# Latent attention block with a routed low-rank feed-forward: three re-orderings, of the bound's norm, of the last head's loads and of the last router

## What was changed

Four things are moved. In each head's list of projections nq stands behind two v groups and no longer behind three; ScalarE's and VectorE's parts of the bound stand two and three steps behind the step of nq, where they stood one and two. In the last head GpSimd issues U at the end of the diagonal steps of query group 2 and V at those of query group 3 (they were at groups 1 and 2). SyncE issues the three first residual loads only once the first attention load has landed. In the output stage the last chunk's 16 router matmuls go in front of its 16 U matmuls, in place of between them, with a semaphore of their own (rt_pe), and VectorE does the last but one chunk's router at the start of its step, in place of behind its first group.

```diff
--- before.py
+++ after.py
@@ -106,7 +106,7 @@
         "at_st1", "at_st2", "o_pe", "x2_ev", "at_in0",
         "at_in1", "ta_pe", "ta_ev", "xr_in0", "xr_in1", "xr_in2", "xr_in3",
         "xr_in4", "out_st0", "out_st1", "out_st2", "out_st3", "out_st4",
-        "l2_var", "l2_log", "l2_rstd", "h2_rdy", "t2_pe", "t2_ev", "hu_pe",
+        "l2_var", "l2_log", "l2_rstd", "h2_rdy", "t2_pe", "t2_ev", "hu_pe", "rt_pe",
         "m8_rdy", "re_act", "z_rdy", "zt_pe", "zt_ev", "out_pe", "out_ev",
         "awb_pe")
 
@@ -208,7 +208,7 @@
     qn = [("qn", h, t) for t in range(4)]
     v = [("v", h, t) for t in range(4)]
     nk, nq = [("nk", h, 0)], [("nq", h, 0)]
-    order = kn + qr + qn[:1] + nk + qn[1:] + v[:3] + nq + v[3:]
+    order = kn + qr + qn[:1] + nk + qn[1:] + v[:2] + nq + v[2:]
     size = {"kn": (4, 216), "qn": (12, 216), "qr": (12, 216), "v": (16, 57), "nk": (8, 110),
             "nq": (8, 110)}
     return [(kind, at, t, *size[kind]) for kind, at, t in order]
@@ -383,6 +383,7 @@
                             e.wait_ge(S[f"at_st{b}"], 16 * len(range(b, n + 1, NAT)))
                         for c in range(NA):
                             sync_load_at(e, c)
+                        e.wait_ge(S["at_in0"], 16)
                         for c in range(3):
                             sync_load_x(e, c)
             for b in range(NAT):
@@ -472,8 +473,8 @@
                         dg = B(A_P + 512 * (st % NP) + 128 * r, 128)
                         e.tensor_tensor(dg, dg, B(O_KEEP, 128), ALU.mult).then_inc(
                             S["mask_rdy"], 1)
-                    if h == NH - 1 and j == 4 * qg + 3 and qg < 3:
-                        pool_load_last(e, qg)
+                    if h == NH - 1 and j == 4 * qg + 3 and qg != 1:
+                        pool_load_last(e, max(0, qg - 1))
 
         def pool_load_last(e, part):
 
@@ -700,12 +701,26 @@
                     if c >= 1:
                         e.wait_ge(S["z_rdy"], c)
                     h2t = P_H2T + 2048 * (c % 2)
-                    for k in range(16):
-                        e.matmul(PB(6), B(h2t + 128 * k, 128), B(P_UA + 512 * k, 512),
-                                 start=(k == 0), stop=(k == 15), skip_group_check=True)
-                        m = e.matmul(PB(7, 0, NE), B(h2t + 128 * k, 128), B(P_WR + 32 * k, 32),
-                                     start=(k == 0), stop=(k == 15), skip_group_check=True)
+                    pe_up(e, c, h2t)
+
+        def pe_up(e, c, h2t):
+
+            for k in range(16):
+                if c == NTC - 1:
+                    pe_router(e, k, h2t)
+            for k in range(16):
+                m = e.matmul(PB(6), B(h2t + 128 * k, 128), B(P_UA + 512 * k, 512),
+                             start=(k == 0), stop=(k == 15), skip_group_check=True)
+                if k == 15:
                     m.then_inc(S["hu_pe"], 1)
+                if c < NTC - 1:
+                    pe_router(e, k, h2t)
+
+        def pe_router(e, k, h2t):
+            m = e.matmul(PB(7, 0, NE), B(h2t + 128 * k, 128), B(P_WR + 32 * k, 32),
+                         start=(k == 0), stop=(k == 15), skip_group_check=True)
+            if k == 15:
+                m.then_inc(S["rt_pe"], 1)
 
         def pe_proj(e, num, kind, whose, part, first, end, size):
 
@@ -876,7 +891,7 @@
                     for num, kind, whose, part, _, end, size in FILL[h][n]:
                         if end == size:
                             dve_proj(e, num, kind, whose, part)
-                    if h + 1 < NH and n == min(NQ_STEP[h] + 2, NS - 1):
+                    if h + 1 < NH and n == min(NQ_STEP[h] + 3, NS - 1):
                         dve_bias(e, h + 1)
                     if st >= 1:
                         dve_gen(e, st - 1)
@@ -899,10 +914,10 @@
 
         def dve_out_step(e, i):
 
-            if i == NTC + 1:
+            if NTC <= i <= NTC + 1:
                 dve_router(e, i - 2)
             for g in range(4):
-                if g == 1 and 2 <= i <= NTC:
+                if g == 1 and 2 <= i < NTC:
                     dve_router(e, i - 2)
                 if i < NTC:
                     if g == 0:
@@ -933,7 +948,7 @@
 
             scp = PB(7, 0, NE)
             m8, em, ga = F(F_RT, 8), F(F_RT + 32, 32), F(F_RT + 64, 32)
-            e.wait_ge(S["hu_pe"], c + 1)
+            e.wait_ge(S["rt_pe"], c + 1)
             e.max(m8, scp)
             e.drain()
             e.tensor_scalar_mul(ST(S_NEGM1), F(F_RT, 1), -1.0).then_inc(S["m8_rdy"], 1)
@@ -955,6 +970,7 @@
             e.tensor_scalar(ST(S_F0 + c % 3), ST(S_GA), 0.2, 0.9, ALU.mult, ALU.add)
             z = B(P_Z + 512 * (c % 2), 512).rearrange("p (s r) -> p s r", r=RK)
             hu = PB(6).rearrange("p (s r) -> p s r", r=RK)
+            e.wait_ge(S["hu_pe"], c + 1)
             e.tensor_tensor(z, hu, em.unsqueeze(2).to_broadcast([128, NE, RK]),
                             ALU.mult).then_inc(S["z_rdy"], 1)
 
@@ -1156,7 +1172,7 @@
                     o, w = 128 * r, 512 - 128 * r
                     e.activation(B(A_P + 512 * (st % NP) + o, w), PB(st % 2, o, w), ACT.Exp,
                                  bias=F(F_NB + h % 2, 1), scale=SCALE).then_inc(S["exp_act"], 1)
-                    if h + 1 < NH and n == min(NQ_STEP[h] + 1, NS - 1):
+                    if h + 1 < NH and n == min(NQ_STEP[h] + 2, NS - 1):
                         act_bound(e, h + 1)
                     if st == NS * (NH - 1) + AT_STEP + 1:
                         act_at_out(e, 0)
@@ -1193,7 +1209,7 @@
                 for half in range(2):
                     e.wait_ge(S["t2_pe"], 2 * c + half + 1)
                     if c >= 2:
-                        e.wait_ge(S["hu_pe"], c - 1)
+                        e.wait_ge(S["rt_pe"], c - 1)
                     e.activation(B(P_H2T + 2048 * (c % 2) + 1024 * half, 1024), PBH(4 + half),
                                  ACT.Copy).then_inc(S["t2_ev"], 1)
             if i >= 2:
```

## The program it belongs to

```python
# x: (8, 2048, 2048), 16 heads, nope 128, rope 64, v 128
def attn(h):                                   # h = layernorm(x)
    q  = rmsnorm(h @ q_a_w, q_a_ln_w) @ q_b_w              # 2048 -> 1536 -> 16 x 192
    kv_raw = h @ kv_a_w                                    # 2048 -> 512 + 16 x 64
    kv = rmsnorm(kv_raw[..., :512], kv_a_ln_w) @ kv_b_w    # 512 -> 16 x (128 + 128)
    k  = concat([kv[..., :128], k_rope], -1);  v = kv[..., 128:]
    probs = softmax(causal(q @ k.T / sqrt(192)))
    return (probs @ v) @ o_w

def ffn(h):                                    # h = layernorm(x)
    sc = h @ Wr.T                              # 32 slots, the top 2 are kept
    g  = softmax(sc) * top2_mask;  g = g / (g.sum() + 1e-8)
    hU = einsum('bth,shr->btsr', h, U)         # r = 16, so 512 columns
    out = einsum('bts,btsr,srh->bth', g, hU, V)
    return out * (0.9 + 0.2 * (g @ sigmoid(attr @ Wa[0])))

x = x + attn(layernorm(x));  x = x + ffn(layernorm(x))
```

## Where the time went without the edit

| | before |
|---|---|
| three timed runs | 1595.68, 1625.12, 1874.12 us |
| profiled execution | 1595.74 us |
| span of the slowest core in it | 1594.1 us (all cores 1587.4 to 1594.1) |
| granted TensorE clock, by core | 0.988 to 0.992 |
| PE busy | 1483.1 us (93%) |
| DVE, ACT, POOL busy | 657.2, 570.8, 236.9 us (41%, 36%, 15%) |
| the chain that ended last | PE 87%, DVE 3%, issue 3%, DMA 3%, ACT 2% |
| the 40 steps of one middle head | 48.6 us |

### One profiled run, no edit

The page is one execution under the profiler, slowest core; times in us unless marked ns, Lnnn a source line. Parts: engine busy times, 40 slices in busy tenths (PEclk is TensorE's granted clock), DMA queues, the critical chain, the costliest instruction groups (busy, mean ns, idle before and its releaser), DMA issues.

```text
span 1594.1 us, 29488 instructions; the slowest of 8 cores (1587.4 to 1594.1 us)
## 1 busy us (share of the span) xinstructions
PE 1483.1 (93%) x10130; PEld 800.7 (50%) x10321; DVE 657.2 (41%) x1241; ACT 570.8 (36%) x963; POOL 236.9 (15%) x404
## 2 busy tenths in 40 slices
PE   3899999999899999999999999999968999999997
PEld 2444444444455555555555555555534555555543
DVE  5752222221443443443443434443412445544554
ACT  3442111100045555555455455555552222222221
POOL 0222344100212111112221121111120000000000
PEclk9999999999999999999999999999988999999999
DMA  9730222243932121021211112110078022322322
GB/s 232 225 87 1 40 40 40 50 93 80 149 67 47 35 44 35 11 47 34 47 32 21 38 38 44 35 35 11 21 135 229 27 93 107 133 104 98 130 80 106
DMA packets 62381, 116.43 MB, mean 73 GB/s; under 512 B 37664, under 2 KB 41888, under 8 KB 55712
## 3 DMA queue, kind: packets, MB, share of 16 engines
q0 software_dynamic: 12336, 38.94, 15.3%
q1 hardware_dynamic: 49904, 75.58, 14.4%
HBM read 124.09 MB, written 29.36 MB: 96 GB/s over the span
## 4 chain that ended last, share of the span: by engine, by line
PE 87%; DVE 3%; issue 3%; DMA 3%; ACT 2%; DVEq 1%; SPq 0%; POOL 0%; ACTq 0%; POOLq 0%
PE PS L541 21%; PE PS L738 15%; PE PS L661 14%; PE PS L762 7%; PE PS L782 7%; PE PS L760 6%; PE PS L704 4%; PE PS L732 3%; PE PS L676 3%; PE PS L727 3%; DMA attn_spill<-AB 1%; DVE AB L979 1%; PE PS L639 1%; ACT AB L1157 1%; PE PS L686 1%
## 5 line engine op out<-in xcount | busy, mean ns | idle before, releaser
L1157 ACT ACTIVATE AB<-PS,AF 128x512 bf16<-128x512 f32 (+3 forms) x640 | 394.7, 623 | 323.2 <-PE PS L762 319.3
L541 PE MATMUL PS<-AB 128*128 128x512 bf16 x1503 | 334.1, 382 | 7.6 <-ACT AB L1052 6.0
L738 PE MATMUL PS<-AB 128*128 128x512 bf16 x1106 | 302.1, 379 | 3.1 <-DVE AB L977 0.5
L541 PEld LDWEIGHTS PS<-AB 128*128 128x128 bf16 x1536 | 150.7, 98 | 189.3 <-issue 12.9
L782 PE MATMUL PS<-AB 128*128 128x129 bf16 x2176 | 230.3, 221 | 2.4 <-POOL AB L473 1.9
L782 PEld LDWEIGHTS PS<-AB 128*128 128x128 bf16 x2176 | 167.5, 98 | 129.1 <-issue 19.8
L661 PE MATMUL PS<-AB 128*128 128x512 bf16 x996 | 227.7, 379 | 1.5
L760 PE MATMUL PS<-AB 128*128 128x512 bf16 (+3 forms) x590 | 204.2, 346 | 26.5 <-ACT AB L1157 24.5
L762 PE MATMUL PS<-AB 128*128 128x512 bf16 (+1 forms) x639 | 222.8, 349 | 3.1 <-ACT AB L1157 0.4
L473 POOL TENSOR_TENSOR AB<-AB 128x128 bf16<-128x128 bf16 x256 | 117.7, 461 | 426.7 <-ACT AB L1157 425.5
L738 PEld LDWEIGHTS PS<-AB 128*128 128x128 bf16 x1152 | 109.7, 98 | 114.3 <-issue 8.3
(11 more groups left out here) (103 smaller groups left out, 1154.4 us busy)
## 6 DMA issues: line engine op xcount, KB each, us to landing
AB<-x SPq DMA_DIRECT2D x17, 1024.0 KB, 6.7
AF<-x SPq DMA_DIRECT2D x15, 1024.0 KB, 7.3
AB<-wab POOLq DMA_DIRECT2D x24, 512.0 KB, 6.5
out<-AB SPq DMA_DIRECT2D x9, 1024.0 KB, 4.5
AB<-ow POOLq DMA_DIRECT2D x16, 512.0 KB, 22.4
attn_spill<-AB SPq DMA_DIRECT2D x64, 128.0 KB, 1.9
AB<-attn_spill SPq DMA_DIRECT2D x16, 512.0 KB, 6.3
AB<-qbn POOLq DMA_DIRECT2D x16, 384.0 KB, 7.5
```

Source lines behind the costliest of these rows:

```text
L541: m = e.matmul(PB(2 + u % NU), B(weight_at(n) + 128 * k, 128), B(O_LN1 + 2048 * k + 512 * g, 512), start=(k == 0), stop=(k == 15), skip_gr ...
L738: m = e.matmul(PB(bank), B(w + 128 * k, 128), B(O_QLAT + 2048 * k + 512 * part, 512), start=(k == 0), stop=(k == size - 1), skip_group_che ...
L1157: e.activation(B(A_P + 512 * (st % NP) + o, w), PB(st % 2, o, w), ACT.Exp, bias=F(F_NB + h % 2, 1), scale=SCALE).then_inc(S["exp_act"], 1)
```

## A guess before measuring

TensorE was taken to bound the kernel nearly everywhere, so the gain is its idle time at three places: 16 + 15 - 5 + 4 = 30 us off 1595.7, so 1566 us, with a range of 1555 to 1582 us.

## Measured

The edit saved 1.6% of the run time.

The changed kernel took 1571.82 us (median; 1571.14 to 1572.02) against 1595.68 us for the kernel before (a single run; measured again beside the experiments, it took 1594.1 to 1597.9 us): a ratio of 0.984, with a 95% interval of 0.982 to 0.986, so 1.6% faster, some 24 us. Some executions of eight-core programs here have one die at a lower granted clock and are longer; the ranges and ratios given here leave these slow runs out, and the medians are over all runs.

A forecast was written before the change was run, and what follows sets the result against it.

The forecast's parts named there:

- the 2% line: 1564 us, the time at which the kernel is 2% faster; chance of over 2% faster 0.43, within 2% 0.54.
- The heads: Once a head, at the bound in ScalarE's queue: 15 TensorE waits of about 1.2 us nearly vanish, minus 16 us.
- The last head: First attention load: with U and V later, most of its 14.5 us wait goes, minus 15 us; output stage gives back 5.
- The tail: Last V group to z's transposes: router steps run under U, minus 3 us; about 1 us from the chunk before.
- The way to the other side: Delayed loads hold the output stage (20 us back), nq waits for squares in every head (15 us): 1600 us; slower 0.03.

## Review

### Why two of the prediction's three parts failed, though its total came near

The main cause of the gain is the place of the bound (the bias of the next head's exponentials) in ScalarE's queue, which ScalarE works through in order. Before, ScalarE came to the bound's two small activations while VectorE was still working on the maxima and stood 2.25 us in the head that was looked at, and TensorE stood 1.4 us behind it in each of 15 heads. After, ScalarE stands 0.55 us there, and TensorE's waits for exponentials fell from 24.5 to 3.0 us over the whole span. With that part of the change alone the kernel took 1572.5 us, against 1571.8 us with all of it and 1595.7 us before. The two other parts gave nothing that the time of the slowest core shows.

Point by point:

- **The direction and the total.** The forecast was 1566 us, 30 us off; the time was 1571.8 us, 24 us off. It lies in the stated range of 1555 to 1582 us, and it is faster by 1.6%, under the 2% line near which the forecast stood.
- **The heads: right mechanism, too small a size.** The prediction took 15 waits of about 1.2 us, the mean of all 21 waits, and 16 us in sum. Between 400 and 1150 us the trace of the kernel before had 15 waits of this kind with 21.5 us in sum, 1.4 us for each head, and in the changed kernel the last head's first store, which shows all that the heads gained, came 22.2 us sooner. With this part alone the time fell by some 23 us. The prediction did not tell its two halves apart: ScalarE's and VectorE's later steps alone, with nq where it was, gave some 17 us (1579.0 us), nq's new place alone some 6 us (1590.4 us).
- **The last head: this step failed.** The prediction said that later loads of U and V would let the last head's first store (128 KB) and the attention load, which is issued only when that store has landed, meet less traffic: 15 us off, of which 5 would be given back. The wait was 14.5 us before and 14.5 us after on the slowest core. Two things were overlooked. The store is issued 1 us behind the first of four loads of output weights (o_w, 2 MB), which the change leaves in place, and took 22.2 us before and 22.7 us after; with those loads issued 1.9 us behind it, it took 2.0 us. And U and V, though behind later steps, were issued at 1152 and 1161 us, still before the attention load at 1165 us. On two of the eight cores the store took 15.6 us and the wait fell to 8 us, but the time is that of the slowest.
- **Why less traffic there would not have helped much.** The prediction named the reason (the bytes are the same) and took 5 us for it, where it is nearly all. With the o_w loads put behind the store, the attention wait vanished, and 15.3 us of waits for o_w and V stood in its place, at 1569.8 us. With 2 of the 6.4 MB of these weights left out as well (so that the output stage computes with old data), the kernel took 1555 to 1559 us and those waits fell to 3.5 us. In the changed kernel DMA was 0.74 busy from 1140 to 1150 us, 1.00 to 1.05 from there to 1190 and 0.68 to 1200, some 54 us of work from the first load on. TensorE comes to the attention load 23 us behind the first load, and to U and V 43 us behind it (at 1184 us, in the kernel with the attention load in time); of the orders tried, each only chose which wait shows it.
- **How the small store comes to be so slow** is not isolated here. Behind the first o_w load it lands in 22 us, ahead of it in 2.0 us, and the head's three later stores, beside the loads, took 29.8 to 44.7 us in that kernel, while a 512 KB attention load issued 0.2 us behind the first o_w load took 8.9 us. The Trainium skill ("DMA: Bandwidth & Descriptors", section "Queues, rings and completion order") says that each DMA engine goes round the queues that have work, a packet at a time. The store is cut into 256-byte pieces and stands in another queue than the large loads, so its 22 us could come from such turns; but no run here tells packets apart, and this is not shown.
- **The tail: this step failed too; 4 us were counted, none came.** The prediction said that VectorE's router steps of the last chunk would run under TensorE's U (3 us) and that the earlier router of the chunk before would give 1 us. The first did not happen: TensorE had the router done at 1550.7 us, and VectorE began at 1555.8 us, because in its queue the router stands behind the addition of the fourth V group, whose matmuls TensorE does behind U. The second gave 0.6 us (8.8 in place of 9.3 us from the first V group of output step 16 to the transposes of that chunk's gated product z, as a mean of the eight cores), and 0.4 us of it was lost at the last chunk, for a reason that is not isolated. From that V group to the end it is 29.8 us in both kernels as a mean of the eight cores. With VectorE's order changed as well, its first router step came 1.4 us after the router's first matmul and the tail took 27.4 us. The slowest cores alone would mislead here: in that of the kernel before, half of the last U ran at a granted clock of 0.50 and took 2.0 us longer, which none of its seven other cores show.
- **The way to the other side** was a longer wait for delayed loads and a wait of nq for its squares in every head. Neither came: no wait for U, V or the residual appears in the changed kernel, and nq waits only once, 2.0 us in head 0's own projections for VectorE's copy, where a v group had waited as long before.

So the sum was 6 to 8 us too small in the heads (16 for some 22 to 24) and 14 us too large in the last head (10 for nothing) and the tail (4 for nothing), and these errors cancelled in part. That the total came near is luck.

### What to carry to other kernels

When a wait ends with a load that waits for a store, follow it back to the issue of both before moving other traffic: here the store took 22 us behind the first of the weight loads and 2.0 us ahead of it. But if DMA is fully busy across the whole stretch, ask how many bytes must land there: here another order only moved the wait to the next reader. A short dependent step in an in-order queue costs its wait to everything behind it, so count where it stands relative to its input on each engine: one loop step later was worth some 17 us here, and moving the router ahead on TensorE was worth nothing until VectorE's queue had the same order (then 2.4 us). For a repeated wait take the group's whole total from the waits view, not a mean times a count. And before a gain of 1 or 2 us is read from the slowest core's trace, compare the same stretch over all cores.

### What was not expected of the hardware

- A 128 KB store in 256-byte pieces took 22 us to land beside 2 MB of weight loads, the first of them issued 1 us before it, and a 512 KB load behind it 13 us; the median of all 64 such stores of the changed kernel was 2.0 us and of the 16 loads 5.9 us.
- With all loads in flight at once (attention, residual, U and V), in the kernel with the attention load in time, a V load took 40 us from issue to landing, though DMA moved 220 to 250 GB/s in the 20 us behind its issue.
